# A folded row sum in the first layer: last two VectorE folds replaced by three more one-column TensorE products

### Which function is being tuned?

```python
def _L0_gnn_ref(x, adj, W, b):
    h = x @ W.T + b
    A = adj + jnp.eye(adj.shape[0], dtype=adj.dtype)
    rowsum = A.sum(axis=1)
    r_inv_sqrt = jnp.power(rowsum, -0.5)
    r_inv_sqrt = jnp.where(jnp.isinf(r_inv_sqrt), 0.0, r_inv_sqrt)
    A_norm = r_inv_sqrt[:, None] * A * r_inv_sqrt[None, :]
    return A_norm @ h
...
x = _layernorm(x + _L0_gnn_ref(x, adj, L0_gnn_W, L0_gnn_b))
```

### What does the change do?

`partial` stops at 512 columns, which is four tiles of 128. `sum_of` multiplies each of the four tiles by the column of ones and adds the four products up in PSUM, in the same element column as before.

```diff
 def sum_of(k):
     pe.wait_ge(s_part, k + 1)
-    nc.tensor.matmul(ps[:, LAST_BANK, SUM_AT + k:SUM_AT + k + 1], acc[:, 0:P], ones[:, :], start=True,
-                     stop=True).then_inc(s_sum, 1)
+    for i in range(4):
+        last = nc.tensor.matmul(ps[:, LAST_BANK, SUM_AT + k:SUM_AT + k + 1], acc[:, i * P:(i + 1) * P],
+                                ones[:, :], start=(i == 0), stop=(i == 3), skip_group_check=True)
+    last.then_inc(s_sum, 1)
...
 link(nc.vector.tensor_tensor(acc[:, :], acc[:, :], a[:, 3 * QUARTER:], ALU.add))
-for width in (4 * P, 2 * P):
-    link(nc.vector.tensor_tensor(acc[:, 0:width], acc[:, 0:width], acc[:, width:2 * width],
-                                 ALU.add))
-last = nc.vector.tensor_tensor(acc[:, 0:P], acc[:, 0:P], acc[:, P:2 * P], ALU.add)
-last.then_inc(s_part, 1)
+nc.vector.tensor_tensor(acc[:, 0:4 * P], acc[:, 0:4 * P], acc[:, 4 * P:8 * P],
+                        ALU.add).then_inc(s_part, 1)
```

### What does the profiler show before the change?

One profiled execution on the slowest core, in us unless ns is written; L12 is line 12 of the kernel. 1 busy time (PEld: TensorE's weight loads), 2 busy tenths in 40 slices (PEclk: granted clock), 3 DMA queues, 4 the chain that ended last, 5 costly groups with the idle time before them and its releaser, 6 DMA issues. The chain is left out here.

```text
span 2627.6 us, 51804 instructions
## 1 busy us (share of the span) xinstructions
PE 2455.5 (93%) x21389; PEld 2238.0 (85%) x21389; DVE 1609.9 (61%) x2394; ACT 1203.2 (46%) x1373; POOL 741.8 (28%) x920
## 2 busy tenths in 40 slices
PE   4889989999699999999999997879999999999999
PEld 3789969998399999999999997479999994447999
DVE  5884333335799999999999993734445550003433
ACT  4664140002678888888888883445443210000000
POOL 1553000003456656656656630640000000000000
PEclk8899989999899999999999998989999999999999
DMA  9594656677433443443343331357878877887885
GB/s 371 218 343 180 251 230 257 255 259 281 164 139 132 164 159 131 154 169 130 142 181 131 134 128 42 131 206 244 274 253 286 304 295 293 312 300 283 301 305 186
DMA packets 115237, 572.74 MB, mean 218 GB/s; under 512 B 9856, under 2 KB 68768, under 8 KB 84768
## 3 DMA queue, kind: packets, MB, share of 16 engines
q1 hardware_dynamic: 110496, 568.81, 59.3%
q10 hardware_dynamic: 4608, 2.10, 0.3%
HBM read 535.08 MB, written 35.80 MB: 217 GB/s over the span
## 5 line engine op out<-in xcount | busy, mean ns | idle before, releaser
L1247 PE MATMUL banks<-hW,region 128*128 128x128 f32 x6144 | 770.3, 279 | 0.0
L1247 PEld LDWEIGHTS banks<-hW,region 128*128 128x128 f32 x6144 | 717.7, 192 | 0.0
L898 POOL TENSOR_SCALAR row<-row 128x1024 f32<-128x1024 f32 x128 | 358.7, 2811 | 518.4 <-DMA row<-in_adj_dram 498.3
L1194 DVE SCALAR_TENSOR_TENSOR region<-banks,region 128x1024 f32<-128x1024 f32 x384 | 452.1, 1216 | 30.7 <-ACT banks L1287 22.1
L1287 ACT ACTIVATE banks<-banks 128x1024 f32<-128x1024 f32 x384 | 382.1, 1007 | 104.5 <-PE banks L1237 102.7
L866 DVE CUSTOM_DVE_ANT_0 region<-row,ebc 128x4096 f32<-128x4096 f32 x96 | 426.4, 4441 | 0.5 <-DMA ebc<-e_spill 0.4
L876 ACT ACTIVATE region<-region,stats 128x4096 f32<-128x4096 f32 x96 | 355.5, 3703 | 0.0
L1741 PE MATMUL banks<-xw_ones,wgt 128*128 128x129 f32 x2048 | 253.4, 276 | 11.8 <-DVE wgt L2023 11.8
L1237 PE MATMUL banks<-mrow,prow 128*128 128x128 bf16 x3072 | 234.8, 219 | 22.3 <-DVE region L1194 20.9
L1741 PEld LDWEIGHTS banks<-xw_ones,wgt 128*128 128x128 f32 x2048 | 238.5, 191 | 17.0 <-DVE wgt L2023 15.5
L1789 PE MATMUL banks<-xw_ones,blk 128*128 128x128 f32 x2048 | 228.9, 275 | 0.0
(11 more groups left out here) (267 smaller groups left out, 2626.7 us busy)
## 6 DMA issues: line engine op xcount, KB each, us to landing
blk<-in_adjT_blk_dram SPq DMA_DIRECT2D x64, 2048.0 KB, 8.1
region<-in_adjT_blk_dram SPq DMA_DIRECT2D x58, 2048.0 KB, 8.0
row<-in_adj_dram SPq DMA_DIRECT2D x32, 2048.0 KB, 9.5
blk<-in_adj_dram SPq DMA_DIRECT2D x32, 2048.0 KB, 7.9
ebc<-in_adjT_blk_dram SPq DMA_DIRECT2D x27, 2048.0 KB, 7.9
cos_spill<-expd SPq DMA_DIRECT2D x48, 512.0 KB, 4.1
mirror<-cos_spill SPq DMA_DIRECT2D x48, 512.0 KB, 6.9
row<-in_adjT_blk_dram SPq DMA_DIRECT2D x7, 2048.0 KB, 9.2
```

The source lines that it names most:

```text
L898: nc.gpsimd.tensor_scalar(piece, piece, 0.0, None, ALU.is_equal).then_inc(s_mask, 1)
L1194: nc.vector.scalar_tensor_tensor(out=wgt[q % WGT][:, :], in0=ps[:, 2 * (q % BANKS):2 * (q % BANKS) + 2, :] .rearrange("p a c -> p (a c)"), ...
L1247: last = nc.tensor.matmul(ps[:, 6 + u, h * D:(h + 1) * D], wgt[q % WGT][:, k * P:(k + 1) * P], hW[:, (j * HEADS + h) * D:(j * HEADS + h + ...
```

### How long did it take before?

| what | before |
|---|---|
| time, median of 3 runs (range) | 2627.21 us (2626.86 to 2630.42) |
| the profiled execution: own time / span | 2629.46 us / 2627.6 us |
| busy, whole span: PE / DVE / ACT / POOL | 93% / 61% / 46% / 28% |
| busy in 120 to 160 us: PE / DVE / ACT / POOL | 36.56 / 33.86 / 28.13 / 22.21 us of 40 |
| busy in 200 to 240 us: PE / DVE | 34.51 / 29.20 us of 40 |
| busy in 240 to 280 us: PE / DVE | 39.76 / 8.91 us of 40 |
| ACT `scale_tile` waits for POOL `rinv`, 20 to 230 us | 54.6 us in 26 waits |

### What happened to the run time?

New time over old: 1.0040, so close to no change.

| what | before | after |
|---|---|---|
| time, median of 7 runs (range) | 2627.21 us (2623.53 to 2634.34) | 2638.86 us (2634.12 to 2643.99) |
| ratio to before, 95% interval | | 1.0040 (1.0024 to 1.0055) |
| the profiled execution: own time / span | 2629.46 / 2627.6 us | 2637.46 / 2635.7 us |
| TensorE busy, 120 to 160 / 160 to 200 us | 36.56 / 36.02 us of 40 | 38.91 / 39.13 us of 40 |
| VectorE busy, 120 to 160 / 160 to 200 us | 33.86 / 34.80 us of 40 | 28.64 / 29.94 us of 40 |

The kernel became about 0.4% slower. In a second comparison, on another occasion, it took 2639.01 us (6 runs) beside 2630.25 us for the kernel before (23 runs): 1.0037, from 1.0025 to 1.0050. VectorE lost 5 us of work in 40, TensorE gained 2 to 3 and is nearly full.

The account below looks back on a forecast made before the run. Three engines were taken to run at nearly one pace, with TensorE alone setting the layer's end from about 215 us. A 5 us gain less about 3 us for sums gave net 2 us less: 2625 us, from 2618 to 2633 us.

Parts of the forecast that it names:

- The folds and their gaps are 0.79 us a block.: VectorE's chain while blocks are summed: dropping folds of 0.426 and 0.292 us with their gaps saves 0.79 us a block.
- One sum holds TensorE for 0.15 us, so three more products are 0.44 us, 14 us over 32 blocks.: TensorE's sums: three more products add about 0.44 us a block to VectorE's wait and TensorE's work, 14 us over 32 blocks.
- VectorE's loop gets 0.35 us shorter.: VectorE's loop for a block: 0.79 us of folds saved against 0.44 us of products, 0.35 us shorter.
- GpSimd's five steps run slower beside the folds, and some 0.3 us of that goes with them, so the common loop can shorten by 0.3 us, in 16 blocks, 5 us.: ScalarE's wait for GpSimd's refinement: some 0.3 us may go in about 16 blocks where TensorE has room, gaining 5 us.
- Where TensorE is full the sums cost 0.44 us each, about 3 us; the rest falls into its idle time.: Blocks 15 to 17 and from 25 on: sums cost 0.44 us each, about 3 us; TensorE's idle time takes the rest.
- The rival: VectorE's 1.2 us folds meet GpSimd's steps; ScalarE waits 0.4 us more in 22 blocks: 2639 us; slower side's chance 0.17.

### Why was the prediction wrong?

The prediction was 2625 us, from 2618 to 2633 us; the kernel took 2638.86 us, 11.7 us more than before, and 8.8 us more in the second comparison. The main cause is the price of the three added products. Each of them needs two full loads of 128 weight columns, however short the matmul behind them, and so holds TensorE for 0.22 us: 0.67 us more for each of 32 blocks at TensorE's full clock (2.4 GHz), and about 1.25 us at the half (1.2 GHz). Against it stand 0.79 us of VectorE's time for a block. In a block where VectorE sets the pace 0.12 us of them are left; in a block where TensorE sets it nothing is, and up to 0.67 us are lost.

All four combinations were timed in one comparison, with 2630.25 us for the kernel before. With the three products added and no fold taken away the kernel took 21.4 us more (2651.67 us, ratio 1.0087, from 1.0072 to 1.0102); with the folds taken away and no product added it took 5.7 us less (2624.58 us, 0.9981, from 0.9972 to 0.9989); with both it took 2639.01 us. So the products cost 14.4 us where the folds are gone, and the loss is theirs.

- *The folds and their gaps are 0.79 us a block.* Right. The two groups of folds, 23.0 us, vanished.
- *One sum holds TensorE for 0.15 us, so three more products are 0.44 us, 14 us over 32 blocks.* This is the step that failed first. The 0.15 us was the distance from the start of the sum's matmul record to the start of the next one's. The weight loads show what the stream pays: 0.23 us for one product, 0.89 us for four, and 7.37 us from sum to sum became 8.04. The three products are 0.67 us, and their loads rose by 23.0 us over the layer. The 1-column products held the stream for 0.22 us each, as long as products of 128 columns do in the same stretch (6 loads in 0.67 us); both load 128 weight columns. The Trainium skill, "TensorE: Matmul & The Clock Gate", section "LDWEIGHTS (loading the stationary operand)", has the time of a load go by the number of weight columns; the equal times here agree with it.
- *VectorE's loop gets 0.35 us shorter.* By the right price it is 0.12 us, and the trace shows 6.06 us in place of 6.18.
- *GpSimd's five steps run slower beside the folds, and some 0.3 us of that goes with them, so the common loop can shorten by 0.3 us, in 16 blocks, 5 us.* The steps did not get faster: in the mean of the 32 blocks they took 0.437, 0.409, 0.260, 0.204 and 0.190 us before and 0.530, 0.398, 0.190, 0.193 and 0.190 us after, 1.50 us in sum both times, and what the third one won the first one lost. The loop shortened by VectorE's 0.12 us alone, and the lead was never more than about 1.5 us. The 0.3 us is a fair size for what the loop could give with no products added: ScalarE reads, waits for GpSimd and scales in its own loop, and with the folds gone and one product as before the round stopped at 5.89 to 5.99 us and VectorE waited 1.20 us in it. The layer ended 3.3 us earlier then, not 5 us.
- *Where TensorE is full the sums cost 0.44 us each, about 3 us; the rest falls into its idle time.* Right in kind, wrong in size, and not added up as written: blocks 15 to 17 and 25 to 31 are ten, and ten times 0.44 us is 4.4 us. The lead of 1.3 us at 130 us was gone by 209 us, while TensorE was busy for 39.13 of 40 us (160 to 200 us), and the last two rounds from sum to sum took 0.67 us more each. From the lead of 1.3 us, at the twelfth sum, to the last sum, the kernel lost 3.2 us, and the layer ended 1.9 us later. What the sum lacked besides is the clock: in a second trace of the changed kernel TensorE had a granted clock of 0.50 between 56 and 80 us, a sum's eight loads held it for 1.67 us, four rounds took 6.6 to 6.9 us, and the layer ended 5.0 us later.
- *The rival: VectorE's folds come to lie on GpSimd's five steps, and ScalarE waits 0.4 us more in 22 blocks.* It named 2639 us, which is what was measured, but the mechanism did not happen: the five steps took 1.50 us in sum before and after, and ScalarE waited for `rinv` for 54.6 us before and 54.9 us after, in 26 waits each (to 230 us). A time that comes true shows no cause.

What is not settled: in the mean of two traces of each kernel the changed one ends the layer 3.7 us later (1.9 and 5.0 us after the first trace of the kernel before, whose second ended 0.4 us earlier), while the medians differ by 8.8 and 11.7 us. Where the other 5 to 8 us lie is open. Behind the layer the unaltered kernel took 2285.2 and 2290.6 us in two executions and the changed one 2291.3 and 2288.4 us, 2.0 us more in the mean; two executions each can't say more. The kernel with all folds and four products, whose instructions of TensorE are as many as in the change, took 2287.0 us, and one with 192 more instructions of TensorE and no work in them was no slower in all (0.9996, from 0.9987 to 1.0005), which speaks against the length of the stream as a cause. A kernel with 96 idle products in front took 5.3 us more (1.0022, from 1.0012 to 1.0031) with only 1.6 us of them in the layer, which speaks for some delay of the later layers that no run here explains.

### What carries over to other kernels?

Price a small matmul by its weight loads, from the start of its load to the start of the next one, and at both levels of the clock; its own columns may cost next to nothing. Before moving work off an engine, ask what its loop falls back on: here ScalarE's loop stood 0.2 to 0.3 us below VectorE's, so of 0.79 us saved no more than that could count for a round, while TensorE, 91% busy between 120 and 160 us, had to take the work at full price. When an unchanged stretch seems to have moved, take a second trace of the kernel before first.

### What did the runs show of the hardware?

A float32 product of one column has two weight loads in the trace. At the full clock each held the stream for 0.11 us (eight in 0.89 us), at the half for 0.21 us (eight in 1.67 us), the same as a load for a product of 128 columns (six in 0.67 us at the full clock). Two executions of one unaltered kernel differed by 5.4 us in the same 2285 us of code; about half of it lay between 1732 and 1746 us, where the way from the last normed tile to the first weighted one took 7.9 us at a granted clock of 1.00 and 10.5 us at 0.66 (the clock from 1736 to 1746 us). One of GpSimd's 128x1 steps, which took 0.22 us at 239.94 us in the kernel before, with VectorE idle, took 1.17 us beside VectorE's 1.23 us additions, as at 127.00 us in the kernel before and at 145.90 us in the kernel after. The Trainium skill, "GPSIMD Engine Reference", section "1. Specifications", has the two engines share their SBUF interfaces and contend when a VectorE instruction has two SBUF inputs, as these additions have; the trace agrees.
